# Folds of a graph network's products in four 64x64 tiles of TensorE

**Profiler page.** How to read it: one execution, slowest core, us unless ns; L and a number is a source line. 1 busy time by engine, 2 the same in 40 slices (tenths; PEclk the granted TensorE clock), 3 DMA queues, 4 the chain that set the end, 5 groups by cost and what they waited for, 6 DMA issues and landing times.

```text
span 245.5 us, 3636 instructions
## 1 busy us (share of the span) xinstructions
PE 236.3 (96%) x1331; PEld 109.3 (45%) x1331; DVE 146.0 (59%) x263; ACT 101.4 (41%) x176; POOL 108.4 (44%) x98
## 2 busy tenths in 40 slices
PE   7999999999999999999999999999999999999990
PEld 7674554355343534334344344444534334334370
DVE  0475985887690845886797886667411105175564
ACT  2553525231691923733322221322593735542241
POOL 1425184599740000418528438699600002245653
PEclk9999999999999999999999999999999999999999
DMA  7999999600047588570011011000000000000004
GB/s 258 394 330 326 245 211 215 121 0 0 3 104 144 140 193 192 110 152 0 0 47 43 0 43 40 6 0 0 3 0 1 3 0 0 0 3 0 21 24 130
DMA packets 38882, 21.48 MB, mean 88 GB/s; under 512 B 18512, under 2 KB 37008, under 8 KB 38864
## 3 DMA queue, kind: packets, MB, share of 16 engines
q1 hardware_dynamic: 37776, 20.59, 33.4%
q0 software_dynamic: 256, 0.26, 0.7%
q10 hardware_dynamic: 832, 0.39, 0.6%
HBM read 19.14 MB, written 2.10 MB: 86 GB/s over the span
## 4 chain that ended last, share of the span: by engine, by line
PE 90%; DMA 6%; ACT 1%; SPq 1%; POOL 1%; DVE 0%; POOLq 0%; issue 0%
PE pt L543 66%; DMA a_rows<-in_adj_dram 6%; PE ring L550 5%; PE ring L564 3%; PE ring L606 3%; PE ring L602 3%; PE ring L498 3%; PE ring L559 3%; PE ring L574 2%; PE pt L640 1%; PE ring L510 1%; POOL rstd L1089 1%; ACT pt_sb L710 0%; POOLq L124 0%; SPq L441 0%; SPq L429 0%
## 5 line engine op out<-in xcount | busy, mean ns | idle before, releaser
L1035 POOL TENSOR_TENSOR rstd<-var_eps,minus_half 128x8 f32<-128x8 f32 x31 | 50.5, 1642 | 116.2 <-DVE var_eps L873 116.2
L543 PE MATMUL pt<-at,z 128*64 128x512 f32 x384 | 84.9, 595 | 0.0
L543 PE MATMUL pt<-at,xf 128*64 128x512 f32 x240 | 53.9, 595 | 0.0
L543 PEld LDWEIGHTS pt<-at,z 128*64 128x64 f32 x384 | 26.9, 137 | 49.8 <-issue 49.7
L688 ACT ACTIVATE pt_sb<-pt 128x512 f32<-128x512 f32 x39 | 23.2, 596 | 61.8 <-PE pt L543 61.4
L881 DVE TENSOR_TENSOR xf<-y,rstd 128x512 f32<-128x512 f32 x31 | 26.0, 838 | 26.9 <-POOL rstd L1035 26.9
L714 ACT ACTIVATE square<-y 128x512 f32<-128x512 f32 x31 | 19.5, 633 | 45.1 <-DVE y L868 33.9
L891 DVE TENSOR_TENSOR z<-ring,inv_sum 128x512 f32<-128x512 f32 x16 | 10.4, 683 | 34.4 <-PE ring L550 34.4
L543 PEld LDWEIGHTS pt<-at,xf 128*64 128x64 f32 x240 | 16.8, 137 | 30.5 <-issue 30.3
L543 PE MATMUL pt<-at,centred 128*64 128x512 f32 x128 | 29.0, 595 | 0.0
L825 DVE STREAM_TRANSPOSE at<-a_rows 128x512 f32<-128x512 f32 x36 | 23.0, 686 | 2.8 <-DMA a_rows<-in_adj_dram 2.8
(11 more groups left out here) (83 smaller groups left out, 222.2 us busy)
## 6 DMA issues: line engine op xcount, KB each, us to landing
a_rows<-in_adj_dram SPq DMA_DIRECT2D x5, 1024.0 KB, 9.2
a_rows<-in_adj_dram SPq DMA_DIRECT2D x20, 256.0 KB, 6.5
a_rows<-in_adj_dram SPq DMA_DIRECT2D x32, 128.0 KB, 3.4
a_rows<-in_adj_dram SPq DMA_DIRECT2D x4, 512.0 KB, 4.7
centred<-in_x_dram SPq DMA_DIRECT2D x11, 128.0 KB, 4.4
out_dram<-xf SPq DMA_DIRECT2D x7, 128.0 KB, 1.9
centred<-in_x_dram SPq DMA_DIRECT2D x20, 32.0 KB, 3.3
out_dram<-xf SPq DMA_DIRECT2D x20, 32.0 KB, 1.7
```

What stands on the lines that cost most here:

```text
L543: last = nc.tensor.matmul(pt[n % 2][g * feat:(g + 1) * feat, :], source[:, g * tiles + c, :], at[q % AT_SLOTS][:, g, c, :], start=(c == 0) ...
L1035: nc.gpsimd.tensor_tensor(cols_of(rstd, q), cols_of(var_eps, q), minus_half[:, :], ALU.pow)\
```

**Old kernel.**

| | us |
|---|---|
| median of 3 runs (246.44 to 246.71) | 246.5 |
| the profiled execution's own time | 247.28 |
| its span in the trace | 245.5 |
| TensorE matmuls busy | 236.3 |
| VectorE busy | 146.0 |
| GpSimd busy | 108.4 |
| ScalarE busy | 101.4 |

**Computes.**

```python
# adj: (16, 512, 512), x: (16, 512, 64)
x = layernorm(x + (adj / clip(rowsum(adj), 1)) @ x)
x = layernorm(x + (adj @ x) @ W1.T)
d = rowsum(adj) ** -0.5                        # Chebyshev, four orders
L = eye - d[:, None] * adj * d[None, :]
T0 = eye; T1 = L; T2 = 2 L T1 - T0; T3 = 2 L T2 - T1
x = layernorm(x + sum(T[k] @ x @ W2[k] for k in range(4)) + b2)
x = layernorm(x + adj @ (x @ W3) + b3)
```

**Change tried.** All folds but the first three (MEAN of pairs 0 to 2) become sixteen matmuls of 64x64 with 64 columns, on four tiles of the array in turn: the row half is the graph, the column half is the half of the node tile. Each graph's result goes to a bank of its own in a pair of banks, and two folds share a pair where they can. The transposes become products with the identity. The rows of the powers stay where the copy put them (`power_t`), x/d is turned into `x_t`, and one fold of CHEB2 adds four weighted terms in the bank. The last feature of x/d, which the centred weights don't need, carries 1/d, so the bias enters by the weights; the residual enters as identity in the weight of x/d; and since the norm removes a factor, d is left out of the product and its effect on epsilon goes into the variance. The stacking, `mix`, the multiply by d, the add of the residual in this layer and one add of a bias are gone. The weights are set up one section later, and the order of folds in some sections is another.

```diff
-    ([(CHEB0, 0), (LINEAR, 3)], [[(CHEB0, 0), (LINEAR, 3)]]),
-    ([(CHEB2, 1), (CHEB2, 2)], [[(CHEB2, 1), (CHEB2, 2)]]),
+    ([(CHEB0, 0), (LINEAR, 3)], [(CHEB0, 0), ("x", 0), (LINEAR, 3)], [((CHEB0, 0), (LINEAR, 3)), (("x", 0),)]),
+    ([(CHEB2, 1), (CHEB2, 2)], [(CHEB2, 1), (CHEB2, 2)], [((CHEB2, 1),), ((CHEB2, 2),)]),
...
+        def banks_of(use):
+            unit = unit_of(use)
+            both = two_banks[(len(SINGLES) // 2 + UNITS.index(unit)) % PAIRS_OF_BANKS]
+            own = slice(unit.index(use) * nodes // 2, (unit.index(use) + 1) * nodes // 2)
+            return both[:, :].rearrange("p (b c) -> p b c", b=2)[:, :, own]
...
             def turn_x(q):
                 use = ("x", q)
...
                 for t in range(tiles):
-                    last = nc.tensor.transpose(bank_of(use)[:, t * P:(t + 1) * P],
-                                               x_over_d[q % SLOTS][:, 2 * t:2 * t + 2, :], ident[:, :])
+                    for g in range(2):
+                        for h in range(2):
+                            half = graph_rows(h)
+                            last = nc.tensor.matmul(banks_of(use)[graph_rows(g), h, t * feat:(t + 1) * feat],
+                                                    x_over_d[q % SLOTS][half, 2 * t + g, :], ident[half, half],
+                                                    start=True, stop=True)
...
+            def fold_term(use, rows_t, weight, row_tiles, first, final):
+                for t in row_tiles:
+                    for h in range(2):
+                        for g in range(2):
+                            n = t * P + h * feat
+                            last = nc.tensor.matmul(
+                                banks_of(use)[h * feat:(h + 1) * feat, g, t * feat:(t + 1) * feat],
+                                rows_t[graph_rows(g), n:n + feat], weight(graph_rows(g)),
+                                start=first and t == row_tiles[0], stop=final and t == row_tiles[-1],
+                                skip_group_check=True)
+                return last
...
+                if s == CHEB2:
+                    wait_banks(pe, use)
...
+                    for k, rows_t in enumerate((x_t[q % SLOTS], rows_t_of(CHEB0, q), rows_t_of(CHEB1, q))):
+                        fold_term(use, rows_t, lambda own: w_power[own, k, :], all_tiles, k == 0, False)
+                    pe.wait_ge(pt_copied, product_count(s, q))
+                    last = fold_term(use, rows_t_of(s, q), lambda own: w_power[own, 3, :], all_tiles, False, True)
                 else:
+                    wait_banks(pe, use)
+                    pe.wait_ge(pt_copied, product_count(s, q))
+                    if s == LINEAR:
+                        pe.wait_ge(w1_centred, 1)
+                        last = fold_term(use, rows_t_of(s, q), lambda own: w1_sb[own, :], all_tiles, True, True)
+                    elif s == CONV:
+                        pe.wait_ge(weights_centred, 5)
+                        last = fold_term(use, rows_t_of(s, q), lambda own: w3_sb[own, :], all_tiles, True, True)
+                    else:
+                        last = fold_term(use, rows_t_of(s, q), lambda own: ident[own, own], all_tiles, True, True)
...
-            def mix(q):
...
             def normalise(s, q):
                 k = q % SLOTS
                 dve.wait_ge(rstd_done, norm_count(s, q))
+                if s == CHEB2:
+                    nc.vector.tensor_tensor(graphs_of(xf[k]), graphs_in((s, q)), by_graph(rstd, q), ALU.mult)\
+                        .then_inc(norm_done, 1)
+                    return
```

More of the change, by code:

```diff
@@ new lines @@
+    ([(LINEAR, 7), (CHEB0, 4)], [(LINEAR, 7), ("x", 4), (CHEB0, 4)], [((LINEAR, 7), (CHEB0, 4)), (("x", 4),)]),
+    ([(CHEB0, 5), (CHEB0, 6)], [(CHEB0, 5), ("x", 5), ("x", 6), (CHEB0, 6)],
+     [((CHEB0, 5), (CHEB0, 6)), (("x", 5), ("x", 6))]),
+    ([(CHEB0, 7), (CHEB1, 4), (CHEB1, 5)], [(CHEB0, 7), (CHEB1, 4), ("x", 7), (CHEB1, 5)],
+     [((CHEB0, 7), (CHEB1, 4)), (("x", 7),), ((CHEB1, 5),)]),
+    ([(CHEB1, 6), (CHEB2, 4), (CHEB1, 7)], [(CHEB1, 6), (CHEB2, 4), (CHEB1, 7)],
+     [((CHEB1, 6),), ((CHEB2, 4),), ((CHEB1, 7),)]),
@@ L46 @@
+    ([(CHEB2, 5), (CHEB2, 6)], [(CHEB2, 5), (CHEB2, 6)], [((CHEB2, 5),), ((CHEB2, 6),)]),
+    ([(CHEB2, 7), (CONV, 4)], [(CHEB2, 7), (CONV, 4)], [((CHEB2, 7),), ((CONV, 4),)]),
+    ([(CONV, 5), (CONV, 6)], [(CONV, 5), (CONV, 6)], [((CONV, 5), (CONV, 6))]),
 ]
 LAST = (CONV, 7)
[L48 to L55, removed]
+PRODUCTS = FIRST + [step for products, _, _ in SECTIONS for step in products] + [LAST]
@@ L56, with folds_of @@
+def folds_of(uses):
+    return [use for use in uses if use[0] != "x"]
+FOLDED = FIRST + [step for _, uses, _ in SECTIONS for step in folds_of(uses)] + [LAST]
 NORM_STEPS = [step for step in FOLDED if step[0] in NORMS]
-PART_STEPS = [step for step in FOLDED if step[0] in (MEAN, CHEB2)]
-BIAS_STEPS = [step for step in FOLDED if step[0] in (LINEAR, CHEB2)]
+Y_STEPS = [step for step in NORM_STEPS if step[0] != CHEB2]
 POWER_STEPS = [step for step in FOLDED if step[0] in (CHEB0, CHEB1)]
 LINEAR_STEPS = [step for step in FOLDED if step[0] == LINEAR]
-COPIED_STEPS = [step for step in PRODUCTS if step[0] != CHEB2]
@@ L64 @@
[L64 to L68, removed]
+CHEB2_STEPS = [step for step in FOLDED if step[0] == CHEB2]
+X_USES = [use for _, uses, _ in SECTIONS for use in uses if use[0] == "x"]
+PASSING = [step for step in PRODUCTS if step[0] not in (CHEB0, CHEB1)]
@@ L77 @@
 CENTRE_IN = {4: 4, 5: 5, 6: 6, 7: 7}
[L80 to L96, removed]
+SINGLES = [("job", job) for job in range(8)]
+for q, use in enumerate(FIRST):
+    SINGLES += [("job", job) for job in range(8 * q + 8, 8 * q + 11)]
+    SINGLES += [("w1", 0)] if q == 1 else []
+    SINGLES += [use] + [("job", job) for job in range(8 * q + 11, min(8 * q + 16, EARLY))]
+HALVES = [("half", 0), ("half", 1)]
+USES = SINGLES + [use for _, uses, _ in SECTIONS for use in uses] + HALVES
+UNITS = [unit for _, _, units in SECTIONS for unit in units] + [(half,) for half in HALVES]
 def resnorm_kernel(nc, x, adj, w1, w2, b2, w3, b3, out):
@@ L147, in resnorm_kernel @@
         pt_sb = [sb(f"pt_sb{k}", [P, nodes]) for k in range(ROWS_T)]
-        first_two = [[sb(f"first_two{k}_{g}", [P, nodes]) for g in range(2)] for k in range(SLOTS)]
-        last_two = [[sb(f"last_two{k}_{g}", [P, nodes]) for g in range(2)] for k in range(LAST_SLOTS)]
+        x_t = [sb(f"x_t{k}", [P, nodes]) for k in range(SLOTS)]
+        power_t = {s: [sb(f"power_t{s}_{k}", [P, nodes]) for k in range(SLOTS)] for s in (CHEB0, CHEB1)}
         cols = pairs * rows
@@ L172, in resnorm_kernel @@
         b3_sb = sb("b3_sb", [P, 1, feat])
[L173 to L181, removed]
+        w_power = sb("w_power", [P, 4, feat])
+        w_sum = sb("w_sum", [P, 12])
+        w_tmp = power_t[CHEB1][SLOTS - 1][:, :].rearrange("p (k f) -> p k f", f=feat)
+        w2_sb = power_t[CHEB1][SLOTS - 2][:, 0:4 * feat].rearrange("p (k f) -> p k f", f=feat)
+        w2_last = power_t[CHEB1][SLOTS - 2][:, 4 * feat:8 * feat].rearrange("p (k f) -> p k f", f=feat)
+        w1_rows = power_t[CHEB0][SLOTS - 1][0:feat, 0:wide]
+        ident_f = sb("ident_f", [P, feat])
+        b2_masked = sb("b2_masked", [P, feat])
+        pt = [ctx.enter_context(nc.psum_tensor(f"pt{k}", [P, nodes], F32)) for k in range(2)]
+        two_banks = [ctx.enter_context(nc.psum_tensor(f"two_banks{k}", [P, 2 * nodes], F32))
+                     for k in range(PAIRS_OF_BANKS)]
         a_first_half = [sem(f"a_first_half{b}") for b in range(2)]
@@ L295, in bank_of, with unit_of @@
         def bank_of(use):
[L296 to L305, removed]
+            n = SINGLES.index(use) % RING
+            return two_banks[n // 2][:, n % 2 * nodes:(n % 2 + 1) * nodes]
+        def unit_of(use):
+            return next(unit for unit in UNITS if use in unit)
@@ L306, in wait_pt_taken, with wait_filled @@
+        def banks_of(use):
[3 more added lines that the diff above has]
+            return both[:, :].rearrange("p (b c) -> p b c", b=2)[:, :, own]
+        def wait_filled(engine, use):
+            if use in SINGLES:
+                engine.wait_ge(bank_filled, fill_count(use))
             else:
-                wait_stacked(engine, (s, q))
+                engine.wait_ge(bank_filled, max(fill_count(own) for own in unit_of(use)))
@@ L325, in stack_place @@
[L325 to L330, removed]
+                if q >= SLOTS:
+                    engine.wait_ge(bank_filled, fill_count((CHEB2, q - SLOTS)))
+                elif (s, q) == (CHEB0, SLOTS - 1):
+                    engine.wait_ge(bank_filled, fill_count(("w1", 0)))
+                elif s == CHEB1 and q >= SLOTS - 2:
+                    engine.wait_ge(powers_weighed, 5)
+            elif PASSING.index((s, q)) >= ROWS_T:
+                engine.wait_ge(bank_filled, fill_count(PASSING[PASSING.index((s, q)) - ROWS_T]))
@@ L343, in wait_taken, with wait_bank, wait_banks @@
             elif s == "x":
```

(265 more changed lines are left out.)

281 lines of the change are left out of this document (114 added, 167 removed).

**Forecast.** The prediction took TensorE to bound the kernel, 236.3 of 245.5 us busy. Its sum was 246.5 - 11 (folds) + 3 (waits for copies) = 238.5, plus a 1.5 us margin: 240 us, range 232 to 262.

**Effect.** Run time went up by 4.8%.

| | before | after |
|---|---|---|
| median, us | 246.61 (246.44 to 247.29) | 260.46 (257.08 to 263.34) |
| ratio to before, 95% interval | | 1.0477 (1.0415 to 1.054) |
| profiled execution, its span, us | 247.28, 245.5 | 260.54, 258.6 |
| TensorE: matmuls busy us, records | 236.3, 1331 | 237.3, 3391 |
| VectorE, ScalarE, GpSimd busy, us | 146.0, 101.4, 108.4 | 135.3, 64.7, 101.3 |

A forecast was written before the change was run, and what follows sets the result against it.

The forecast's parts named there:

- the one reason given for a slower kernel: Folds on TensorE: four tiles overlap only two at a time, 28 ns a record, 77 folds 69 us, near 270; slower 0.36.
- four 64x64 tiles work at once: Folds on TensorE: with four tiles at once 14 ns a record, 0.45 us for 32, 35 us for 77 folds.
- the second fold of a section waits for ScalarE's copy: In about eight sections, the wait for the last product's copy (596 ns) gives back some 0.4 us each, 3 us.
- The gain of 8 us: Folds on TensorE: 46 us become 35, saving 11 us; waits for ScalarE's copy give 3 us back.
- The sum: Whole kernel: 246.5 - 11 + 3 = 238.5 us, from folds saved less waits, before the margin.
- the margin of 1.5 us: Added to 238.5 us for waits on the other engines when TensorE comes round sooner, giving 240.
- Off the chain: VectorE, freed of one multiply per pair, and ScalarE, freed of stacking, gain nothing for the end.

**Why the prediction was wrong.**

It forecast 240 us and a faster kernel; 260.46 was measured. That lies within the stated range, 232 to 262, but by luck: the one reason given for a slower kernel was tiles that don't all work at once, and they did. The main cause is not the rate of the folds. Making ready their new weights cost TensorE 9.2 us early on, and their longer program another 6.2 us later: with the extra load left out and GpSimd's set-up moved two sections later the kernel took 251.27 us, and with the first terms of four folds also spread between products it took 245.06, 1.0% below the kernel before by the ratio of executions taken side by side (0.9898, 0.9861 to 0.9936). Both of these kernels have zeros in place of the loaded row of weights, so they leave out a part of the work.

- That four 64x64 tiles work at once, 14 ns a record and 0.45 us a fold, was right: 32 records took 0.47 us, 14.7 ns each. The Trainium skill, "TensorEngine Tiling (Array Packing)", Key Properties, says that different tiles load and multiply in parallel; the trace agrees, with 14.7 ns against 56 for the folds in two tiles. The way to the slower side that the prediction named, tiles that overlap only two at a time with 28 ns a record and 270 us, is not what happened.
- That the second fold of a section waits for ScalarE's copy was right too. The copy shows with 0.61 us in the chain and covers the first fold; two folds with the wait took 1.37 us, against 0.45 + 0.45 + 0.4 forecast. In the kernel with all three edits it stands at eight places of the chain, the count that was forecast.
- The gain of 8 us, 11 from folds less 3 for waits, was too large. With the three losses away the whole kernel took 2.0 us less than the one before (245.06 against 247.05), and the stretch from the first LINEAR product to the end of CONV 5 and 6 took 195.2 us against 198.9, 3.7 less. On the chain in that stretch the folds, with the mixes before, fell from 43.3 to 35.4 us, 7.9 less; ScalarE's copies rose from 1.8 to 4.3 and the products from 153.8 to 155.0. The sum took 0.45 us for every fold, but a fold that follows a product or a wait took 0.62 to 0.69 us, and the spread terms add four such openings. In the kernel before, the first transposing fold behind a product was longer too, 0.59 us against 0.44.
- The step that failed is the margin of 1.5 us for waits on the other engines. The sum priced every fold that the change replaces and nothing of what the change adds elsewhere. Three things that the change adds had a price. The broadcast load of the last row of W2: from 20 to 25 us, while it ran, DMA fell from 369 to 139 GB/s, the first product of pair 2 started 5.4 us later, and the granted clock of the next 10 us was 0.74 and 0.58, part of them at the lower of the two levels. Leaving the load out alone gave 256.18 us. GpSimd's set-up, 6.8 us between a variance and its pow: moving it alone gave 256.61 us. And 2,060 more records with a weight load each, on an engine whose instructions come in packets of 16 KB: at four packet ends it stood still for 0.86 to 1.78 us. Moving the first terms of four folds between products, on top of the other two edits, took 251.27 us to 245.06.
- "Off the chain" was used for work that leaves an engine (VectorE's multiply, ScalarE's stacking), and nothing speaks against it: their busy time fell by 11 and 37 us, and no gain from it shows, though no run tests it alone. It was not asked of the work that was put on GpSimd, at a place where the chain had little room.

Three points stay open. What makes the load dear, the shape of its reads or 128 partitions reading the same rows, was not tried. No kernel was run that has the row loaded more cheaply, so what a complete kernel without the three losses takes is not shown. And of an instruction packet the trace shows the transfer but not when it was asked for; shown is that TensorE went on only 1.3 to 1.6 us behind the end of the packet at each of the four stops, and that spreading the folds ends the stops.

**What to carry to other kernels.**

Cost what a change adds at least as carefully as what it removes: each new load by what else moves at that time, each set-up step by what stands behind it on its engine. Cutting a matmul in small tiles also multiplies the instructions; where a run of them is used up faster than its program arrives, the engine stops, and longer work put between them hides it. An "issue" gap in the middle of a group without a wait, at a multiple of a fixed count of records from the last one (126 to 127 here), is the sign of that.

**What the runs showed that was not expected.**

- Stops at the ends of instruction packets: 0.86 to 1.78 us each in the changed kernel, after 254, 1386 and 254 records. The Trainium skill, "Runtime: NRT & Kernel Launch", Instruction fetch mechanics, says that the program comes in blocks of 16 KiB, 256 instructions, and that crossing a block is mostly hidden. The size agrees: 126 to 127 records with a weight load each make 252 to 254 instructions, and the waits add a few. That the crossing is hidden holds at most of the boundaries of the changed kernel, but not at four behind runs of folds of 14.7 ns a record; there the measurement decides.
- One load of 128 KB, 0.6% of the bytes that the kernel moves, took 12.2 us to land; with it left out the kernel took 256.18 us, 4.3 less.
- A stop can cost twice. With GpSimd's set-up moved alone, one such stop, of 2.59 us, was followed by two products that took 8.71 us in place of 7.02 together; the granted clock of the 5 us behind the stop was 0.66, so part of them ran at the lower level. The executions of the changed kernel spread over 6.3 us (257.08 to 263.34), those of the kernel with all three edits, which has no stops, over 1.2 (243.94 to 245.11). That the clock behind stops makes this spread is argued, not shown.
